# Written-out loops in eight layers on one core, and in the wide attention a third score bank, row sums in the bank of the values, and maxima turned by VectorE

## What was changed

1. `run_steps` and the loop of the wide attention write every step out; there is no loop on the engines any more. Each wait then has a constant value.
2. The first-pass scores rotate over three banks instead of two; TensorE waits for the maximum three blocks back.
3. The row sums go into the bank of the product with the values, after ScalarE has copied the product out (at block (1, 3) of a step instead of (2, 2), into one of two buffers); they are issued at (3, 0) instead of (3, 1). VectorE turns them at (3, 2) instead of (3, 3). The next product waits for that turn instead of for the copy.
4. The maxima are no longer turned by TensorE into PSUM. ScalarE makes the high part and VectorE the low part on the 128 x 16 maxima, VectorE turns both (128 x 32) by its transpose of 32 x 32 blocks, and four DMAs instead of two write the two rows of the query operand.

```diff
@@ -115,11 +115,7 @@
 
-    peeled = max(1, -(-extra // U))
-    for i in range(peeled):
-        for c in range(1, U + 1):
-            step(Step(i, c, count, U))
-    with eng.Fori(peeled, count // U) as i:
+    for i in range(count // U):
         for c in range(1, U + 1):
@@ -652,12 +648,14 @@
         v4 = [ph.sb(f"v4_{r}", [P, TB, P]) for r in range(2)]
-        top = ph.sb("top", [P, 2, TB, HG])
-        top_hi, top_lo = (ph.sb(k, [HG, S], F32R) for k in ("top_hi", "top_lo"))
+        top = ph.sb("top", [P, 2, HG, TB])
+        tops = ph.sb("tops", [P, 2, HG, TB], F32R)
+        topsT = ph.sb("topsT", [P, 32], F32R)
         e = [ph.sb(f"e{r}", [P, HG, TB, S]) for r in range(2)]
...
         ones = ph.sb("ones", [P, 32])
-        o_sb, r_sb, o_norm = (ph.sb(k, [P, S]) for k in ("o_sb", "r_sb", "o_norm"))
+        o_sb = [ph.sb(f"o_sb{r}", [P, S]) for r in range(2)]
+        r_sb, o_norm = (ph.sb(k, [P, S]) for k in ("r_sb", "o_norm"))
         r_tok = ph.sb("r_tok", [P, S // 32])
@@ -670,15 +668,22 @@
         row_loaded = [ph.sem(f"row_loaded{r}") for r in range(RQ)]
-        s_ready, max_done, tt_ready, hi_done, lo_done, st_ready, exp_done, pair_done, pv_done, o_copied = (
-            ph.sem(k) for k in ("s_ready", "max_done", "tt_ready", "hi_done", "lo_done", "st_ready", "exp_done",
+        s_ready, max_done, hi_done, lo_done, tops_turned, st_ready, exp_done, pair_done, pv_done, o_copied = (
+            ph.sem(k) for k in ("s_ready", "max_done", "hi_done", "lo_done", "tops_turned", "st_ready", "exp_done",
                                 "pair_done", "pv_done", "o_copied"))
...
 
-        S_BANK, ST_BANK, PV_BANK, TURN_BANK, PROJ_BANK, Y_BANK = 0, 2, 4, 5, 6, 7
+        S_BANK, ST_BANK, PV_BANK, PROJ_BANK, Y_BANK = 0, 3, 5, 6, 7
+        RS = 3
+
+        def score(st, j, qb):
+
+            k = (16 * ((st.c - 2) % U) + 4 * j + qb) % (16 * U)
+            back = RS if k >= RS else next(d for d in range(1, 2 * RS) if d > k and (k - d) % (16 * U) % RS == k % RS)
+            return S_BANK + k % RS, 16 * (st.n(1) - 1) + 4 * j + qb + 1, back
 
@@ -686,13 +691,9 @@
 
-            for c in range(1, U + 1):
-                step(Step(0, c, NG, U))
-            with eng.Fori(1, B - 1) as i:
+            for i in range(B):
                 for c in range(1, U + 1):
                     step(Step(i, c, NG, U))
-            for c in range(1, U + 1):
-                step(Step(B - 1, c, NG, U))
             for c in range(1, 6):
@@ -720,7 +721,7 @@
                         wait(pool, y_ready, n - 1)
-                        pool.tensor_tensor(o_norm[:], o_sb[:], r_sb[:], ALU.mult).then_inc(o_done, 1)
+                        pool.tensor_tensor(o_norm[:], o_sb[st.slot(5, 2)][:], r_sb[:], ALU.mult).then_inc(o_done, 1)
 
@@ -743,9 +744,10 @@
                         k = st.slot(2, RQ)
-                        sp.wait_ge(lo_done, st.n(2))
-                        for row, part in ((KROWS, top_hi), (KROWS + 1, top_lo)):
-                            sp.dma_start(q4[k][row:row + 1].bitcast(F32), part[:].bitcast(F32)
+                        sp.wait_ge(tops_turned, st.n(2))
+                        rows = q4[k][KROWS:KROWS + 2].rearrange("h j (t a b) -> h (j t) a b", t=TB, a=P // 32)
+                        for a in range(P // 32):
+                            sp.dma_start(rows[:, :, a, :].bitcast(F32), topsT[32 * a:32 * a + 32, :].bitcast(F32)
                                          ).then_inc(row_loaded[k], 16)
@@ -803,21 +805,12 @@
 
-                def scores(n, r, j, qb):
-
-                    wait(pe, max_done, 16 * (n - 1) + 4 * j + qb - 1)
-                    pe.matmul(g.ps[:, S_BANK + qb % 2, :], q4[r][0:KROWS, j, qb * P:(qb + 1) * P],
+                def scores(st, j, qb):
+                    r = st.slot(1, RQ)
+                    bank, k, back = score(st, j, qb)
+                    wait(pe, max_done, k - back)
+                    pe.matmul(g.ps[:, bank, :], q4[r][0:KROWS, j, qb * P:(qb + 1) * P],
                               k4[r][0:KROWS, j, :], start=True, stop=True).then_inc(s_ready, 1)
-
-                def turn_tops(st):
-                    n, t = st.n(2), st.slot(2, 2)
-                    pe.wait_ge(max_done, 16 * n)
-
-                    if st.has(5):
-                        pe.wait_ge(l_turned, st.n(5))
-                    for qb in range(TB):
-                        ins = pe.transpose(g.ps[0:HG, TURN_BANK, qb * P:(qb + 1) * P], top[:, t, qb, :], g.ident[:])
-                    ins.then_inc(tt_ready, 1)
 
@@ -830,7 +823,7 @@
 
-                        wait(pe, o_copied, n - 1)
+                        wait(pe, l_turned, n - 1)
                     for kb in blocks:
@@ -841,13 +834,10 @@
 
-                    if st.has(2):
-                        pe.wait_ge(lo_done, st.n(2))
-                    if st.has(5):
-                        pe.wait_ge(l_turned, st.n(5))
+                    pe.wait_ge(o_copied, st.n(4))
                     for pair in range(2):
                         for j in range(HG):
-                            ins = pe.matmul(g.ps[32 * j:32 * j + 32, TURN_BANK, :], ones[:], e_pair[:, j, pair, :],
+                            ins = pe.matmul(g.ps[32 * j:32 * j + 32, PV_BANK, :], ones[:], e_pair[:, j, pair, :],
                                             start=(pair == 0), stop=(pair == 1))
@@ -868,19 +858,17 @@
                     if st.has(3):
-                        pe.wait_ge(row_loaded[st.slot(3, RQ)], 16 * 2 * st.use(3, RQ))
+                        pe.wait_ge(row_loaded[st.slot(3, RQ)], 16 * 4 * st.use(3, RQ))
                     for j in range(HG):
...
                             if st.has(1):
-                                scores(st.n(1), st.slot(1, RQ), j, b)
+                                scores(st, j, b)
                             if st.has(3):
...
                                 product(st.n(4), st.slot(4, 2), (0, 1))
-                            if (j, b) == (0, 2) and st.has(2):
-                                turn_tops(st)
                             if (j, b) == (0, 3) and st.has(0):
@@ -889,7 +877,7 @@
                                 project_out(st)
-                            if (j, b) == (3, 1) and st.has(4):
+                            if (j, b) == (3, 0) and st.has(4):
                                 sums(st)
@@ -904,8 +892,8 @@
 
-                    wait(act, o_done, n - 1)
-                    act.activation(o_sb[:], g.ps[:, PV_BANK, :], ACT.Copy).then_inc(o_copied, 1)
+                    wait(act, o_done, n - 2)
+                    act.activation(o_sb[st.slot(4, 2)][:], g.ps[:, PV_BANK, :], ACT.Copy).then_inc(o_copied, 1)
 
@@ -933,12 +921,12 @@
 
-                def top_row(st):
-                    act.wait_ge(tt_ready, st.n(2))
-                    if st.has(3):
-
-                        act.wait_ge(row_loaded[st.slot(3, RQ)], 16 * 2 * st.use(3, RQ))
-                    act.activation(top_hi[:], g.ps[0:HG, TURN_BANK, :], ACT.Copy, scale=-1.0).then_inc(hi_done, 1)
+                def high_tops(st):
+                    n, t = st.n(2), st.slot(2, 2)
+                    act.wait_ge(max_done, 16 * n)
+
+                    wait(act, tops_turned, n - 1)
+                    act.activation(tops[:, 0], top[:, t], ACT.Copy, scale=-1.0).then_inc(hi_done, 1)
 
@@ -954,15 +942,15 @@
                                 high(st, PROJ_BANK, q_ready, q_hi, scale, q_hi_done)
-                            if (j, b) == (0, 2) and st.has(2):
-                                top_row(st)
+                            if (j, b) == (0, 1) and st.has(2):
+                                high_tops(st)
                             if (j, b) == (1, 0) and st.has(0):
...
                                 copy_v(st)
-                            if (j, b) == (2, 2) and st.has(4):
+                            if (j, b) == (1, 3) and st.has(4):
                                 copy_out(st)
@@ -980,7 +968,7 @@
                     wait(dve, o_done, n - 1)
-                    dve.transpose(r_sb[:], g.ps[:, TURN_BANK, :]).then_inc(l_turned, 1)
+                    dve.transpose(r_sb[:], g.ps[:, PV_BANK, :]).then_inc(l_turned, 1)
 
@@ -1009,13 +997,19 @@
 
-                def low_top(st):
-
-                    dve.wait_ge(hi_done, st.n(2))
+                def low_tops(st):
+                    n, t = st.n(2), st.slot(2, 2)
+                    dve.wait_ge(hi_done, n)
+                    dve.scalar_tensor_tensor(tops[:, 1], top[:, t], -1.0, tops[:, 0].bitcast(F32), ALU.mult,
+                                             ALU.subtract).then_inc(lo_done, 1)
+
+                def turn_tops(st):
+                    n = st.n(2)
+                    dve.wait_ge(lo_done, n)
                     if st.has(3):
-                        dve.wait_ge(row_loaded[st.slot(3, RQ)], 16 * 2 * st.use(3, RQ))
-                    dve.scalar_tensor_tensor(top_lo[:], g.ps[0:HG, TURN_BANK, :], -1.0, top_hi[:].bitcast(F32),
```

(17 more changed lines are left out.)

## The program it belongs to

```python
# HEADS = 32, DIM_HEAD = 32, b = 8, n = 512, dim = 128
scale = DIM_HEAD ** (-0.5)
qkv = (x @ w_qkv).reshape(b, n, 3, HEADS, DIM_HEAD)
qkv = jnp.transpose(qkv, (2, 0, 3, 1, 4))
q, k, v = (qkv[0], qkv[1], qkv[2])
dots = jnp.einsum('bhnd,bhmd->bhnm', q, k) * scale
attn = jax.nn.softmax(dots, axis=-1)
out = jnp.einsum('bhnm,bhmd->bhnd', attn, v)
out = jnp.transpose(out, (0, 2, 1, 3)).reshape(b, n, HEADS * DIM_HEAD)
out = out @ w_out + b_out
# then a layer norm over the 128 columns, with gamma and beta
```

## Where the time went without the edit

| | before |
|---|---|
| time, median of 3 runs | 4756.03 us (4755.52 to 4759.9) |
| the profiled execution: time, span | 4753.99 us, 4752.2 us |
| instructions | 72240 |
| busy: TensorE matmul, weight load | 3952.8 us (83%), 2533.7 us (53%) |
| busy: VectorE, ScalarE, GpSimd | 3593.6 us (76%), 2700.1 us (57%), 878.0 us (18%) |
| first, last maximum of the wide attention starts | 1492.7 us, 2697.3 us |

### One profiled run, no edit

The page is one execution under the profiler, slowest core; times in us unless marked ns, Lnnn a source line. Parts: engine busy times, 40 slices in busy tenths (PEclk is TensorE's granted clock), DMA queues, the critical chain, the costliest instruction groups (busy, mean ns, idle before and its releaser), DMA issues. The chain is left out here.

```text
span 4752.2 us, 72240 instructions
## 1 busy us (share of the span) xinstructions
PE 3952.8 (83%) x20616; PEld 2533.7 (53%) x20616; DVE 3593.6 (76%) x7812; ACT 2700.1 (57%) x4798; POOL 878.0 (18%) x416
## 2 busy tenths in 40 slices
PE   4887877699995999999999939999669999656635
PEld 2555555488783455555555427888446666432214
DVE  3999998688785677777777568878558888579986
ACT  2888888455552556555655516555259999421202
POOL 0000000000001455555555500000000000025430
PEclk8999999899996999999999969999789999887767
DMA  5222221300004566556656321000063333100000
GB/s 175 32 38 32 32 36 23 88 32 32 16 32 71 82 87 92 86 83 90 90 84 87 51 81 41 16 32 31 19 170 61 59 59 43 26 16 5 7 26 23
DMA packets 239467, 259.77 MB, mean 55 GB/s; under 512 B 83375, under 2 KB 156527, under 8 KB 236884
## 3 DMA queue, kind: packets, MB, share of 16 engines
q1 hardware_dynamic: 239060, 254.97, 29.0%
HBM read 108.86 MB, written 44.34 MB: 32 GB/s over the span
## 5 line engine op out<-in xcount | busy, mean ns | idle before, releaser
L1032 DVE TENSOR_REDUCE at_b_top<-ps 128x1 f32<-128x512 f32 x1024 | 672.4, 683 | 345.8 <-PE ps L809 337.1
L953 ACT ACTIVATE at_b_e<-ps 128x512 f32<-128x512 f32 x1024 | 586.2, 600 | 478.9 <-PE ps L825 473.7
L538 ACT ACTIVATE at_a_e<-at_a_logits,at_a_neg_top 128x512 f32<-128x512 f32 x1024 | 656.2, 716 | 163.8 <-DVE at_a_neg_top L598 163.0
L715 POOL TENSOR_TENSOR at_b_e_pair<-at_b_e 128x1024 f32<-128x1024 f32 x256 | 600.5, 2374 | 582.5 <-PE ps L850 514.3
L462 PE MATMUL ps<-at_a_k,at_a_q 96*128 96x512 f32 x1024 | 479.9, 495 | 203.0 <-DVE at_a_clipped L566 130.4
L1815 ACT ACTIVATE moe_gate<-ps 128x512 f32<-128x512 f32 x512 | 306.0, 598 | 452.2 <-PE ps L1726 446.3
L809 PE MATMUL ps<-at_b_k,at_b_q 96*128 96x512 f32 x1024 | 521.9, 512 | 41.3 <-DMA at_b_k<-at_b_k_hi 21.6
L1921 DVE TENSOR_TENSOR moe_h<-moe_gate,ps 128x512 f32<-128x512 f32 x512 | 351.2, 686 | 207.6 <-ACT moe_gate L1815 188.2
L531 ACT ACTIVATE at_a_eT<-ps 128x512 f32<-128x512 f32 x896 | 461.9, 589 | 17.1 <-PE ps L475 12.4
L1724 PE MATMUL ps<-moe_x_hi,moe_w_hi 128*128 128x512 f32 x1024 | 408.5, 399 | 22.7 <-DVE moe_h L1921 22.7
L594 DVE CUSTOM_DVE_ANT_0 at_a_logits<-ps,at_a_strip 128x512 f32<-128x512 f32 x512 | 340.3, 688 | 112.2 <-PE ps L462 57.7
(11 more groups left out here) (294 smaller groups left out, 6822.0 us busy)
## 6 DMA issues: line engine op xcount, KB each, us to landing
at_b_q<-at_b_q_hi SPq DMA_DIRECT2D x128, 256.0 KB, 5.5
at_b_k<-at_b_k_hi SPq DMA_DIRECT2D x128, 256.0 KB, 5.6
moe_cw<-comb_dram SPq DMA_DIRECT2D x16, 1792.0 KB, 6.5
v<-in_a_va SPq DMA_DIRECT2D x64, 256.0 KB, 3.2
at_a_v<-v SPq DMA_DIRECT2D x64, 256.0 KB, 6.3
at_b_q<-at_b_q_lo SPq DMA_DIRECT2D x64, 256.0 KB, 6.9
at_b_k<-at_b_k_lo SPq DMA_DIRECT2D x64, 256.0 KB, 6.3
moe_stage<-in_moe_w SPq DMA_DIRECT2D x16, 768.0 KB, 4.9
```

Of the source, the lines that this page charges most:

```text
L538: act.activation(e[:, j, qb, :], logits[:, j % 2, qb, :], ACT.Exp, bias=neg_top[:, j % 2, qb:qb + 1]).then_inc(exp_done, 1)
L715: pool.tensor_tensor(e_pair[:, j, :, :], e[r][:, j, 0:2, :], e[r][:, j, 2:4, :], ALU.add).then_inc(pair_done, 1)
L953: act.activation(e[r][:, j, b, :], g.ps[:, ST_BANK + b % 2, :], ACT.Exp).then_inc(exp_done, 1)
L1032: dve.tensor_reduce(top[:, t, qb, j:j + 1], g.ps[:, S_BANK + qb % 2, :], AX_X, ALU.max).then_inc(max_done, 1)
```

## Expected

TensorE was taken to set the pace in the wide attention. Gains of 75 us there, 9 us at its loop edges and 25 us at other loops sum to 109 us: 4756 becomes 4647 us, between 4595 and 4705.

## Timing with the edit

Run time went down by 1.5%.

The kernel took 4685.87 us (median of 4 runs, 4679.94 to 4693.36) against 4757.11 us before (4755.52 to 4759.9): 71 us less, a ratio of 0.985 with a 95% interval of 0.9833 to 0.9868. The profiled execution has a span of 4681.6 us and 63326 instructions, against 4752.2 us and 72240.

The account below looks back on a forecast made before the run.

Parts of the forecast that it names:

- the loops 34 us in all: Written-out loops remove the hand-over at each loop turn: 9 us in the wide attention, 25 us in the other stages.
- six edges at 1.5 us: Wide attention: a step across a loop edge lasts 20.56 us instead of 18.71; removing six edges gives 9 us.
- the wide attention's own changes: Wide attention: 0.36 plus 0.85 less 0.1 is 1.1 us per step, over 68 steps about 75 us.
- Taking TensorE's turn of the maxima away: Wide attention: TensorE's four turns of the maxima go, 0.36 us per step from their start to the next scores.
- sharing the bank of the row sums: Wide attention: the next product waits for VectorE's transpose of the sums, charged at 0.1 us per step.
- The third score bank: Wide attention: TensorE runs further ahead of VectorE, returning 0.5 to 1.2 of 2.2 us waited per step; 0.85 counted.
- VectorE and ScalarE swap an operation over 512 columns for tiny ones: Wide attention: this swap was given no gain or cost, as neither engine is the limit.
- The strongest way to a slower kernel: Wide attention: shared bank stalls TensorE each step; at 2 us per step, 136 us, ending at 4783 us; slower: 0.04.

## Review

### Why the prediction was right or wrong

The kernel became 71 us faster, 4757.11 to 4685.87 us; the forecast was 4647 us, within 4595 to 4705, and 109 us of gain. The direction and the range held; the sum was half as large again as the gain. Its two parts did not fare alike.

**The main cause of the measured gain is the writing out of the loops, 42 us of the 71.** With the loops written out and nothing else changed the kernel took 4715.3 us. Of the 42 us, 35.9 lie outside the wide attention. In the small attention with the clamp a group took 21.54 to 21.67 us in the loop and 21.31 us written out, and 29.24 and 27.08 us across two loop edges, where the profile showed VectorE idle for up to 7.39 us with nothing awaited. Seen from the other end the loops are worth more still: the changed kernel with its loops put back took 4774.9 us, 89 us above the changed kernel. The prediction gave the loops 34 us in all (9 in the wide attention, 25 elsewhere). The mechanism was right, the split was not: outside the wide attention the gain was larger, partly because every looped group, not the edges alone, was slower; inside it was only 3.7 us, because written-out steps there take 18.77 us against 18.70 in the loop, which gives back part of the five edges of about 1.3 us each. The prediction counted six edges at 1.5 us; the one it had read was the dearest of the five.

**The other 29 us are the wide attention's own changes, for which the prediction had 75.** With written-out loops and the old attention a step took 18.80 us on average; with the new attention 18.25 us in batches that nothing disturbs, and 18.34 with the disturbed ones. The prediction said 1.1 us per step. Its terms:

- Taking TensorE's turn of the maxima away, 0.36 us, less 0.1 us for sharing the bank of the row sums: 0.26 us expected. With two score banks and GpSimd's additions shortened, a kernel that differs from the old attention in just these matters and in the additions, a step took 18.53 us, 0.27 below 18.80. These two terms agree together; they were not measured apart.
- The third score bank, 0.85 us per step: this is the step that failed by size. In undisturbed steps it returned 0.28 us (18.53 to 18.25 us, both with the additions shortened; 18.5 us over the whole kernel). TensorE's waits for VectorE did fall, from 133.4 us in 1140 to 78.4 in 1100, but its waits for ScalarE, which empties the two banks of the second-pass scores, rose from 46.3 to 123.7 us. Halving the exponentials shortened the wide attention by 23.8 us and, in undisturbed steps, raised what the third bank returns by 0.23 us (from 0.19 to 0.42, as the mean of seven of a batch's eight steps). By this estimate ScalarE held back about 0.2 of the missing 0.57 us; where the rest went stays open.
- "VectorE and ScalarE swap an operation over 512 columns for tiny ones": the tiny one was not tiny in time. The operation on the low part of the maxima, 128 x 16 numbers, takes 0.17 us when no addition of GpSimd is under way, but its median in the changed kernel is 0.66 us and its longest 3.64 us. It reads both operands from SBUF, and 61 of the 64 end 0.03 to 0.04 us after one of GpSimd's additions, which follow each other every 2.34 us. The old one read one operand from PSUM and took 0.67 to 0.68 us each time, 61 of the 64 times with an addition under way. Three steps of 56 got 1.3 to 1.6 us longer this way.

**What the prediction missed altogether is what the third bank is for.** With two banks and all else as changed the kernel took 4771.22 us, all of the gain lost: 26 of the 64 small operations took over 2 us, and in the 56 steps compared each of the 24 there stopped TensorE for 1.4 to 2.0 us. In 10 of those steps the granted clock averaged 0.92 or 0.93 of full speed, and the 24 steps lasted 20.1 to 22.9 us. With GpSimd's additions cut to 16 of 1024 columns, the same two-bank kernel took 4694.83 us and the three-bank kernel 4676.29. So of the 85 us that the third bank is worth (80 by the ratios to the kernel before, as the two runs are of different sessions), most is the bridging of VectorE's long operation, and 18.5 the rhythm of undisturbed steps. The traces say the same: the 24 long steps with two banks sum to 66.6 us more than the same steps with short additions, and no other step differs by more than 0.03 us.

The Trainium skill's page "SBUF — State Buffer", section "SBUF: two separate sides", says that VectorE and GpSimd share one pair of ports as an exclusive lock, and that a VectorE operation with two SBUF inputs is locked out for the whole of a GpSimd instruction that reads SBUF and started first. The trace agrees in that the operation ended only as an addition ended (0.03 to 0.04 us after it in 61 of the 64 with two banks) and that with short additions none exceeded 0.18 us. But the 2.71 us operation had started 0.36 us before the end of one addition and ended with the next, so an addition that started later than the operation was done before it.

**The two parts do not add up by themselves.** The wide attention's changes with loops kept made the kernel slower, 4774.9 us, 18 us above before; the loops alone gave 42 us; together they gave 71, not 24. The new step leaves a loop edge worse off: five edges cost about 6 us each instead of 1.3. At each TensorE idled 3.1 to 3.7 us with nothing awaited, where the kernel before idled 1.1 to 1.6 us, and the rest is slow matmuls (a granted clock of 0.86 over the step; before, 1.00). The same kernel had 15 operations over 2 us. At all ten edges TensorE resumed 2.7 to 3.3 us after a 16 KB packet of instructions started to come in; before, that packet started 1.5 to 1.7 us ahead of TensorE's last matmul's end, with the new step 0.3 to 0.5 us behind it. Why it comes later was not found, and as no run changed it alone, that it is what TensorE waits for is likely but not shown. The Trainium skill's page "Runtime: NRT & Kernel Launch", section "Instruction fetch mechanics", says that a taken branch whose target is not in the window already loaded forces a fetch of the target page before execution goes on; the packets at the ten edges fit that.

The strongest way to a slower kernel that the prediction named, a stall of TensorE in the shared bank of product and row sums, did not occur: over 1100 us of the changed kernel no wait of TensorE for the transpose of the sums is recorded, and the weight loads of the product waited 115.5 us with nothing awaited, as in the kernel before (116.3 in 1140).

### What to carry to other kernels

Price a moved operation by what else runs at its place, not by its size: an operation with both operands in SBUF that takes 0.17 us by itself took 0.4 to 3.6 us beside long GpSimd instructions, and the same start in the step gave 0.40 or 2.71 us. A buffer that looks worth little by the waits of the mean step may be what keeps rare stalls off the engine that sets the pace, so read the spread of step lengths and of single durations, not only the means. When a change has several parts, time each alone and all together: here one part alone lost 18 us, the other gained 42, and both gained 71.

### What the runs showed of the hardware

- The same operation, started at the same offset in the step (5.18 to 5.21 us after the transpose of the sums) and ending at an addition's end, took 0.40 us in some steps and 2.71 us in others with two banks. Whether it gets in between two back-to-back GpSimd additions is thus open even at equal timing; the records don't show what decides it.
- An idle stretch of TensorE of 1.98 us was followed by a granted clock of 0.92 over the step and a product of 3.49 us instead of 1.92, but another long step (20.70 us) kept a clock of 1.00 after the same 1.98 us. The drop, not the wait, is why ten long steps cost 3.8 to 3.9 us and others 2.3 or less. After idle stretches of 1.1 to 1.6 us, at the loop edges of the kernel before, the clock stayed at 1.00 each time; after 3.1 to 3.7 us it averaged 0.86 each time.
- At a loop's edge TensorE resumed 2.7 to 3.3 us after a 16 KB instruction packet started, at ten edges of two kernels. The edges at which it started later, against TensorE's last work, cost more.
- A loop's edge cost between 1.2 and 8 us, in the same kernel, and the body of one loop ran 0.3 us per group slower than the same code written out while another ran no slower.
